# Post-norm attention layer on TensorE-bound slots: the norm's steps, the y_t turns and one load placed at other slots

### Which function is being tuned?

```python
qk = x @ W_attn + b_attn                  # q, k; v is x itself, by heads
y = causal_attn(q, k, v)
e = v[:, :, 1:] - y[:, :, :-1]
k2 = x[:, :-1] @ W_k2 + b_k2
y2 = causal_attn(q[:, :, 1:], k2, e)      # shifted by one token, zeros first
x = layernorm(x + proj(y) + proj(y2))
x = layernorm(x + ffn(x))                 # ffn is zero beyond batch 0
```

### Which lines change?

It puts steps of a batch at other times. The y_t transposes and copies go from (0, 4) and (1, 4) to (1, 4) and (2, 4), with their waits to match. In USUAL the adds, the four statistics, the variance, the guess, the refinement, the four applies and the store get new slots; the applies and the store come 10 to 20 slots earlier. The load of x_in goes from (6, 3) to (5, 5). On GpSimd the copy into value1 goes from (7, 9) to (7, 4), and the blocks of code for the piece split, the x_t split and the value1 copy come ahead of the block for value2 and the y add, so that in slot 0 the split runs first. No instruction is added or taken away.

```diff
--- before.py
+++ after.py
@@ -55,8 +55,8 @@
 FFN_SLOTS = (3, 4, 5, 7, 8, 9)
 
 
-USUAL = {"proj": ((3, 7), (6, 7)), "added": ((4, 2), (7, 0)), "stats": ((5, 2), (6, 2), (8, 2), (9, 2)),
-         "var": ((10, 3),), "guess": ((10, 4),), "refine": ((10, 5),), "apply": ((11, 6), (11, 7), (12, 6), (13, 6)), "store": ((13, 9),)}
+USUAL = {"proj": ((3, 7), (6, 7)), "added": ((4, 0), (7, 0)), "stats": ((5, 5), (6, 4), (7, 5), (8, 1)),
+         "var": ((8, 3),), "guess": ((8, 4),), "refine": ((8, 5),), "apply": ((9, 6), (10, 6), (11, 6), (12, 6)), "store": ((12, 9),)}
 LAST = {"proj": ((3, 7), (4, 7)), "added": ((3, 9), (4, 9)), "stats": ((4, 1), (4, 3), (5, 1), (5, 2)),
         "var": ((5, 3),), "guess": ((5, 4),), "refine": ((5, 5),), "apply": ((5, 7), (5, 8), (5, 9), (6, 0)), "store": ((6, 1),)}
 
@@ -370,7 +370,7 @@
 
 
                 b = ahead + 1
-                if (place, slot) == (6, 3) and 2 <= b < batches:
+                if (place, slot) == (5, 5) and 2 <= b < batches:
                     if b >= 3:
                         e.wait_ge(s_out, 16 * (b - 2))
                     e.dma_start(x_in[b % 3][:, :, :], x[b].rearrange("(t p) c -> p t c", p=P)).then_inc(s_x, 16)
@@ -478,6 +478,45 @@
                         e.tensor_tensor(neg_l[:, :], neg_f[:, :], neg_h[:, :].bitcast(F32), ALU.subtract).then_inc(s_negl, 1)
 
 
+                ended = time - 3
+                piece = piece_ending(ended // SLOTS % UNITS, ended % SLOTS, ended // SLOTS // UNITS, batches)
+                if piece:
+                    n, i = piece[3], piece[3] % 2
+                    e.wait_ge(s_full, n + 1)
+                    if n >= 2:
+
+                        was, was_hf = [v[:2] for v in PIECES.values() if v[2] == (n - 2) % N_PIECES][0]
+                        e.wait_ge(s_stack[was, was_hf], 16 * TERMS * SIDES * ((n - 2) // N_PIECES + 1))
+                    e.tensor_copy(part_h[i][:, :], part_f[i][:, :]).then_inc(s_split, 1)
+                    e.wait_ge(s_split, 2 * n + 1)
+                    e.tensor_tensor(part_l[i][:, :], part_f[i][:, :], part_h[i][:, :].bitcast(F32), ALU.subtract).then_inc(s_split, 1)
+
+
+                for c in range(halves):
+                    b = ahead + 2
+                    if (place, slot) == (6, (4, 7)[c]) and 0 <= b < batches:
+                        if c == 0:
+                            e.wait_ge(s_xt, 16 * (b + 1))
+                            if b:
+                                e.wait_ge(s_piece, N_PIECES * b)
+                        e.tensor_copy(x_t[HIGH][:, c, :], x_full[:, c, :]).then_inc(s_xsplit, 1)
+                        e.wait_ge(s_xsplit, 2 * (halves * b + c) + 1)
+                        e.tensor_tensor(x_t[LOW][:, c, :], x_full[:, c, :], x_t[HIGH][:, c, :].bitcast(F32),
+                                        ALU.subtract).then_inc(s_xsplit, 1)
+
+
+                if (place, slot) == (7, 4) and 0 <= ahead + 1 < batches:
+                    b = ahead + 1
+                    if b == 0:
+                        e.wait_ge(s_wproj, 32)
+                        e.tensor_tensor(bias2[:, :], bias2[:, :], bias2[:, :], ALU.add).then_inc(s_bias, 1)
+                    e.wait_ge(s_x, 16 * (b + 1))
+                    if b:
+                        e.wait_ge(s_pv, GROUP * (UNITS * (b - 1) + GROUPS))
+                    e.tensor_copy(value1[:, :, :, 0:HEAD_DIM],
+                                  x_in[b % 3][:, :, :].rearrange("p t (h d) -> p t h d", d=HEAD_DIM)).then_inc(s_value1, 1)
+
+
                 done = unit - 2
                 if slot == 0 and 0 <= done < end:
                     b, a, g = unit_parts(done)
@@ -498,45 +537,6 @@
                                         ALU.subtract).then_inc(s_value2, 1)
 
 
-                ended = time - 3
-                piece = piece_ending(ended // SLOTS % UNITS, ended % SLOTS, ended // SLOTS // UNITS, batches)
-                if piece:
-                    n, i = piece[3], piece[3] % 2
-                    e.wait_ge(s_full, n + 1)
-                    if n >= 2:
-
-                        was, was_hf = [v[:2] for v in PIECES.values() if v[2] == (n - 2) % N_PIECES][0]
-                        e.wait_ge(s_stack[was, was_hf], 16 * TERMS * SIDES * ((n - 2) // N_PIECES + 1))
-                    e.tensor_copy(part_h[i][:, :], part_f[i][:, :]).then_inc(s_split, 1)
-                    e.wait_ge(s_split, 2 * n + 1)
-                    e.tensor_tensor(part_l[i][:, :], part_f[i][:, :], part_h[i][:, :].bitcast(F32), ALU.subtract).then_inc(s_split, 1)
-
-
-                for c in range(halves):
-                    b = ahead + 2
-                    if (place, slot) == (6, (4, 7)[c]) and 0 <= b < batches:
-                        if c == 0:
-                            e.wait_ge(s_xt, 16 * (b + 1))
-                            if b:
-                                e.wait_ge(s_piece, N_PIECES * b)
-                        e.tensor_copy(x_t[HIGH][:, c, :], x_full[:, c, :]).then_inc(s_xsplit, 1)
-                        e.wait_ge(s_xsplit, 2 * (halves * b + c) + 1)
-                        e.tensor_tensor(x_t[LOW][:, c, :], x_full[:, c, :], x_t[HIGH][:, c, :].bitcast(F32),
-                                        ALU.subtract).then_inc(s_xsplit, 1)
-
-
-                if (place, slot) == (7, 9) and 0 <= ahead + 1 < batches:
-                    b = ahead + 1
-                    if b == 0:
-                        e.wait_ge(s_wproj, 32)
-                        e.tensor_tensor(bias2[:, :], bias2[:, :], bias2[:, :], ALU.add).then_inc(s_bias, 1)
-                    e.wait_ge(s_x, 16 * (b + 1))
-                    if b:
-                        e.wait_ge(s_pv, GROUP * (UNITS * (b - 1) + GROUPS))
-                    e.tensor_copy(value1[:, :, :, 0:HEAD_DIM],
-                                  x_in[b % 3][:, :, :].rearrange("p t (h d) -> p t h d", d=HEAD_DIM)).then_inc(s_value1, 1)
-
-
                 now_due = due("var", time)
                 if now_due:
                     b = now_due[0]
@@ -610,7 +610,7 @@
                         e.activation(neg_f[:, :], misc[0:64, 0:P], ACT.Copy, scale=-1.0).then_inc(s_negh, 1)
 
                 for hf in range(halves):
-                    if (place, slot) == ((0, 4), (1, 4))[hf] and 0 <= ahead - 1 < batches:
+                    if (place, slot) == ((1, 4), (2, 4))[hf] and 0 <= ahead - 1 < batches:
                         b = ahead - 1
                         e.wait_ge(s_yt_pe, halves * b + hf + 1)
                         if b:
@@ -742,8 +742,8 @@
                 b = ahead - 1
                 if 0 <= b < batches:
                     for hf in range(halves):
-                        if (place, slot) == ((0, 4), (1, 4))[hf]:
-                            e.wait_ge(s_full, min(N_PIECES * (b + 2) + 1 + hf, N_PIECES * batches))
+                        if (place, slot) == ((1, 4), (2, 4))[hf]:
+                            e.wait_ge(s_full, min(N_PIECES * (b + 2) + 2 + hf, N_PIECES * batches))
                             e.wait_ge(s_added, GROUPS * b + GROUPS // halves * (hf + 1))
                             if hf:
                                 e.wait_ge(s_yt, halves * b + 1)
@@ -768,9 +768,9 @@
                         e.wait_ge(s_wsplit, 4)
                     if n:
                         e.wait_ge(s_full, n)
-                    if place == 0 and ahead >= 1:
+                    if place == 1 and ahead >= 1:
                         e.wait_ge(s_yt, halves * ahead - 1)
-                    if place == 1 and ahead >= 1:
+                    if place == 2 and ahead >= 1:
                         e.wait_ge(s_yt, halves * ahead)
                     if place == 4 and ahead >= 1:
                         e.wait_ge(s_attended, 2 * ahead - 1)
```

More of the change, by code:

```diff
@@ L478, in _ @@
                         e.tensor_tensor(neg_l[:, :], neg_f[:, :], neg_h[:, :].bitcast(F32), ALU.subtract).then_inc(s_negl, 1)
[L481 to L498, removed]
                 ended = time - 3
@@ L537, in _ @@
                                   x_in[b % 3][:, :, :].rearrange("p t (h d) -> p t h d", d=HEAD_DIM)).then_inc(s_value1, 1)
+                done = unit - 2
+                if slot == 0 and 0 <= done < end:
+                    b, a, g = unit_parts(done)
+                    chans = slice(g * GROUP * HEAD_DIM, (g + 1) * GROUP * HEAD_DIM)
+                    y = y_sum[b % 2][:, :, chans].rearrange("p t (h d) -> p t h d", d=HEAD_DIM)
+                    e.wait_ge(s_normal, done + 1)
+                    if a:
+                        if g == 0:
+                            e.wait_ge(s_value2, GROUPS * (b + 1))
+                        e.tensor_tensor(y, y, y_second[g % 2][:, :, :, :], ALU.add).then_inc(s_added, 1)
+                    else:
+                        nxt = x_next[:, :, chans].rearrange("p t (h d) -> p t h d", d=HEAD_DIM)
+                        if g == 0:
+                            e.wait_ge(s_next, 32 * (b + 1))
+                        if b >= 1:
```

(3 more changed lines are left out.)

### What did one profiled run look like?

How to read it: one execution, slowest core, us unless ns; L and a number is a source line. 1 busy time by engine, 2 the same in 40 slices (tenths; PEclk the granted TensorE clock), 3 DMA queues, 4 the chain that set the end, 5 groups by cost and what they waited for, 6 DMA issues and landing times.

```text
span 2332.0 us, 65054 instructions
## 1 busy us (share of the span) xinstructions
PE 2271.2 (97%) x19670; PEld 1317.6 (56%) x19670; DVE 2075.4 (89%) x9178; ACT 1784.2 (77%) x3392; POOL 1570.3 (67%) x2535
## 2 busy tenths in 40 slices
PE   6999999999999999999999999999999999999997
PEld 3555555555555555555555555555555555555454
DVE  5889999999999999999999999999999999999655
ACT  3577788887877888788888887887888788878743
POOL 4577777777777776777777777777776777776432
PEclk7899999999999999999999999999999999999999
DMA  7556556556665565556556556555565566555121
GB/s 120 93 95 105 106 95 105 99 104 114 107 108 102 101 110 98 103 110 117 105 96 104 105 99 113 107 109 101 102 111 96 102 112 116 106 94 96 49 59 59
DMA packets 171909, 235.09 MB, mean 101 GB/s; under 512 B 26280, under 2 KB 87344, under 8 KB 171568
## 3 DMA queue, kind: packets, MB, share of 16 engines
q1 hardware_dynamic: 170608, 229.37, 55.0%
q10 hardware_dynamic: 960, 1.57, 0.5%
HBM read 58.34 MB, written 17.30 MB: 32 GB/s over the span
## 4 chain that ended last, share of the span: by engine, by line
PE 88%; ACT 5%; DMA 2%; issue 2%; DVE 2%; SPq 1%; POOL 1%; ACTq 0%; POOLq 0%; DVEq 0%
PE out_t L680 26%; PE score_t L719 23%; PE misc L784 13%; PE score L730 10%; PE out_t L758 6%; PE misc L814 5%; ACT heads_t L602 4%; PE misc L751 2%; PE score L872 2%; DMA stack_q<-neg_l 1%; SPq L386 1%; PE score L888 1%; PE misc L797 1%; DMA stack_q<-part_l 1%; DVE junk L936 0%
## 5 line engine op out<-in xcount | busy, mean ns | idle before, releaser
L936 DVE CUSTOM_DVE_ANT_0 junk<-score,mask_rows 128x384 bf16<-128x384 f32 (+3 forms) x3584 | 1681.1, 516 | 166.7 <-PE score L730 145.7
L576 ACT ACTIVATE prob<-score_t 128x512 f32<-128x512 f32 x2560 | 1367.7, 595 | 249.8 <-PE score_t L719 245.3
L457 POOL TENSOR_SCALAR_AFFINE_SELECT prob<-prob 128x512 f32<-128x512 f32 (+1 forms) x1280 | 707.8, 559 | 577.5 <-ACT prob L576 530.0
L719 PE MATMUL score_t<-stack_q,stack_k 50*128 50x128 f32 (+5 forms) x4096 | 954.0, 356 | 10.1 <-DVE max_cols L936 5.5
L730 PE MATMUL score<-stack_k,stack_q 48*128 48x512 f32 (+3 forms) x4096 | 951.4, 345 | 3.6 <-DMA stack_q<-part_l 1.8
L719 PEld LDWEIGHTS score_t<-stack_q,stack_k 50*128 50x128 f32 (+1 forms) x4096 | 606.8, 186 | 521.6 <-ACT prob L576 315.5
L680 PE MATMUL out_t<-prob,value 128*17 128x512 f32 (+3 forms) x8192 | 653.1, 437 | 0.0
L730 PEld LDWEIGHTS score<-stack_k,stack_q 48*128 48x128 f32 x4096 | 611.0, 188 | 26.5 <-DVE max_cols L936 10.3
L936 DVE DVE_READ_ACCUMULATOR2_ANT max_cols<- 128x1 f32 x4096 | 339.7, 83 | 0.0
L680 PEld LDWEIGHTS out_t<-prob,value 128*17 128x17 f32 x8192 | 184.0, 96 | 208.2 <-issue 123.0
L512 POOL TENSOR_TENSOR part_l<-part_f,part_h 128x512 fp32r<-128x512 f32 x192 | 245.1, 1276 | 15.4
(11 more groups left out here) (99 smaller groups left out, 1733.1 us busy)
## 6 DMA issues: line engine op xcount, KB each, us to landing
stack_k<-part_h SPq DMA_DIRECT2D x512, 128.0 KB, 4.4
stack_k<-part_l SPq DMA_DIRECT2D x256, 128.0 KB, 5.2
stack_q<-part_h SPq DMA_DIRECT2D x248, 128.0 KB, 4.2
x_full<-x_turned SPq DMA_DIRECT2D x32, 512.0 KB, 12.1
x_in<-L_attn_x SPq DMA_DIRECT2D x32, 512.0 KB, 5.2
layer_out<-x_in SPq DMA_DIRECT2D x32, 512.0 KB, 5.4
stack_q<-part_l SPq DMA_DIRECT2D x124, 128.0 KB, 5.1
x_next<-L_attn_x SPq DMA_DIRECT2D x32, 384.0 KB
```

Of the source, the lines that this page charges most:

```text
L457: e.affine_select(out=view, in_=view, compare_op=ALU.is_ge, fill=0.0, base=-unit_parts(unit)[1], pattern=[[0, runs], [0, cut], [1, P]], ch ...
L576: e.activation(prob[pair % RING][:, slot % 2 * 512:slot % 2 * 512 + 512], score_t[time % KEY_DEPTH][:, :], ACT.Exp, scale=1.0 / np.sqrt(HE ...
L719: done = e.matmul(score_t[now % KEY_DEPTH][:, col:col + n], keys[rows, pair, kb * P:(kb + 1) * P], stack_q[b % 2][rows, pair, kb * P:token ...
L936: e.tensor_tensor_reduce(junk[count % JUNK][:, 0:n], score[number % MAX_DEPTH][:, col:col + n], mask, 1.0, -3e38, ALU.add, ALU.max, max_co ...
```

### How long did it take before?

| | before |
|---|---|
| time, median of 3 | 2338.2 us (2333.76 to 2338.57) |
| profiled execution, its own time | 2333.76 us |
| its span | 2332.0 us |
| PE busy | 2271.2 us (97%) |
| DVE busy | 2075.4 us (89%) |
| ACT busy | 1784.2 us (77%) |
| POOL busy | 1570.3 us (67%) |

### What happened to the run time?

Run time went up by 0.56%.

| | before | changed |
|---|---|---|
| median | 2337.5 us (2333.76 to 2338.57) | 2348.54 us (2346.93 to 2356.68) |
| ratio | | 1.0056, 95% interval 1.0043 to 1.007: slower |
| span of the profiled execution | 2332.0 us | 2351.4 us |

The account below looks back on a forecast made before the run. The prediction took TensorE to bound the kernel where the change acts. From 2338 us it took off 2 for gains and added 1 for costs, about 2337 us, range 2323 to 2350.

Parts of the forecast that it names:

- TensorE as the bound: Steady stretch: TensorE is busy 794.46 of 800 us, its own waits 1.2 us, all on the DMA of neg_l.
- the same sum of work: On TensorE: work unchanged, so at most 5.54 us of idle per 800 us could come back, about 15 us over the span.
- SyncE's wait: SyncE's 60.8 us in 12 waits on the x_in store mostly goes; not on TensorE's path; shared gain 0 to 3 us.
- GpSimd's order: On GpSimd the piece split (0.61 + 1.28 us) runs ahead of the 0.73 us add; shared gain 0 to 3 us.
- y_t and one apply more: ScalarE, places 1 and 2: 7.57 and at most 7.97 us fit units of 8.43 and 8.18; cost 0 to 2 us.
- The strongest rival: ScalarE, full in places 1 and 2, hands heads_t and neg_f over 0.3 us late each batch: 2348 us; slower overall 0.22.
- The guess close behind the statistics: Guess two slots behind the last statistics: may add a fraction of a microsecond to GpSimd's and ScalarE's waits.

### Why was the prediction wrong?

**The main cause.** The kernel went from 2337.5 to 2348.54 us because two of VectorE's four batch-norm statistics a batch (0.42 us each) left slot 2 for a place where its row maxima stand back to back: the first went from (5, 2) to (5, 5), the third from (8, 2) to (7, 5). In each case VectorE then read the last score bank of the unit late. TensorE, which may overwrite a bank only after that read, stood still, and the unit became 0.20 us longer (by medians). The weight load for the bank waited 0.36 us instead of 0.20 us (medians of 28 batches). With nothing but the four statistics moved, the kernel before took 2349.4 us. With the four put back in the changed kernel (and the norm behind them spaced out) it took 2338.12 us against 2338.13 us. The second, moved to (6, 4), and the fourth, moved to (8, 1), cost nothing that shows.

**The step that failed.** The prediction costed what the change does to ScalarE, GpSimd and SyncE, and passed over VectorE, though the row that it read had VectorE busy for 743.48 of 800 us, more than ScalarE's 643.46. The change moved all four statistics out of slot 2. That term, taken as nothing, measured 0.33 us a batch, about 10 us, where the prediction forecast 2337 us, a microsecond faster. With the first statistics instruction alone moved from (5, 2) to (5, 5), its unit became 0.207 us longer and the kernel 7 us slower.

**TensorE as the bound.** That TensorE is busy for 794 of 800 us and waits for 1.2 us was read as "full of its own work". It isn't: the changed kernel showed 794.42 us and the same 1.2 us of waits, and did 7172 matmuls instead of 7207. The rows of neighbouring matmuls overlap (each some 0.4 us long, begun 0.24 us apart), so a stop of 0.1 to 0.2 us shortens the overlap and leaves no gap. It shows as idle time ahead of the weight load. In the unit of the first statistic TensorE began to load the weights for the third bank 0.12 us after VectorE had read the bank that it overwrites, in all 28 batches and in the kernel before too: VectorE was on TensorE's path there. So the argument that TensorE keeps the same sum of work, and can change by its idle time only, had no ground. That no wait of TensorE names a thing was no proof that it was off TensorE's path.

**SyncE's wait and GpSimd's order.** The prediction put the end of SyncE's 5.07 us a batch of waiting for the store, together with GpSimd's new order, at a gain of 0 to 3 us. The wait did end, and SyncE waits for the applies instead (40.8 us in 800 us, where the store had cost it 60.8). It was worth nothing: the changed kernel with the statistics back at their old slots and the norm spaced out took 0.9999 (0.9989 to 1.0009) of the time before.

**ScalarE.** That y_t and one apply more would fit into places 1 and 2 held: its wait for TensorE ahead of heads_t rose from 32.8 to 35.6 us in 800 us. y_t moved its time from place 0 (-0.218 us) to place 2 (+0.243 us). The strongest rival in the prediction, by which ScalarE is late with heads_t, named 2348 us. That time was measured, but by luck, as ScalarE wasn't late. The changed kernel with the y_t turns alone put back at (0, 4) and (1, 4) was slower, 2359.31 us, as TensorE then waited for GpSimd's y add, 0.446 us a batch.

**The guess close behind the statistics** (the variance stands two slots behind the last one, the guess three) cost nothing that can be seen. The prediction allowed a fraction of a microsecond for it. ScalarE waited 3.8 us for the variance in 800 us, where it had waited 4.7.

What stays open: no run moved the third or the fourth statistic alone, so their shares are read from where the time appears in the unit. When the first and the third were put back to (5, 2) and (7, 2) and the other two left at (6, 4) and (8, 1), the kernel still took 2346.35 us, and the stretches from (7, 2) and (0, 2) together 16.91 us instead of 16.87. VectorE's add to x_in (0.69 us at (7, 0)) leaves only 0.1 us free at (7, 2). Why the stretch from (0, 2) was then 0.16 us longer than in the changed kernel (median 8.36 us against 8.20), though the fourth and the aggregation stood at the same slot in both, isn't shown.

### What carries over to other kernels?

In a kernel whose engines walk one schedule in order, a move is costed on the engine that runs the moved instruction, at the spot where it lands: is there a hole, and is the buffer behind it deep enough? An engine at 93% has such holes only in certain slots, here some 0.46 us behind slot 2 and in one unit 0.1 us. When PE reads as 99% busy, compare the number of matmuls in a fixed window, cut the trace at a marker that comes once a unit, or look at the idle time ahead of the weight loads. Never take the busy share as proof that it has no stops. A step that is put close behind what it waits for can hold up the work that feeds TensorE: with all four statistics put back in the changed kernel, but the first apply one slot behind the refinement, ScalarE waited 1.84 us a batch and the kernel took 2390.45 us.

### What did the runs show of the hardware?

TensorE's stops of up to 0.2 us are not in its idle time: six matmuls took 1.12 us instead of 0.96 with no gap shown, because rows that overlap hid the stop. The weight load ahead of the late bank had 0.36 us of idle instead of 0.21. It followed the end of VectorE's read by 0.12 us in both kernels.

VectorE's statistics instruction of 0.42 us delayed the next maximum by 0.34 us and the unit by 0.20 us. VectorE's pause of 0.18 us ahead of the maxima of the next slot 0 took up the rest: 0.03 us of it was left.

One instruction of ScalarE that waited 1.84 us lengthened the unit by 1.60 us.
